# Edge work moved into attention, one-hot rows moved three blocks, feed-forward weights split by ScalarE and VectorE

### What does this kernel compute?

```python
xn = layernorm(x)                                  # x: 1024 x 512
x = x + gnn(xn, edge_index, ...) + mix(xn, ...)    # two branches
x = x + experts(layernorm(x))
...
def mix(x):                                        # 2 layers
    h = layernorm(x) * s1 + b1
    q, k, v = heads(h @ Wq + bq), heads(h @ Wk + bk), heads(h @ Wv + bv)
    x = x + linear_attention(softmax_kernel(q), softmax_kernel(k), v) @ Wo + bo
    h2 = layernorm(x) * s2 + b2
    x = x + gelu(h2 @ W1 + c1) @ W2 + c2           # 512 -> 2048 -> 512
...
def graph_conv(h):                                 # 17408 edges, sorted by dst
    agg = segment_sum(h[src], dst, num_segments=1024)
    return agg @ W_rel.T + b_rel + h @ W_root.T
```

### What was edited?

The feed-forward weights (numbers 5 to 14 of a layer, without 14 in layer 0) are no longer split by GpSimd: behind fixed blocks ScalarE casts a piece to the high part and VectorE subtracts the low part. The one-hot rows of window n are made behind blocks 4+7n to 7+7n (before: 1+7n to 4+7n), and the window is counted behind block 10+7n (before: 6+7n). The three steps of the edge work stand ahead of the context of the first three head pairs in the attention of layer 0, and the maximum over partitions follows that of pair 1. In the graph branch, the root products of two blocks run ahead of the waits, the adjacency is waited for in halves, and the largest edge count is taken two tiles earlier.

```diff
-BAND = len(BLOCK_NO) // (NW // LAYERS) - 1
+FIRST_PART, BAND = KT, len(BLOCK_NO) // (NW // LAYERS) - 1
 def window_behind(block):
-    n, place = divmod(BLOCK_NO[block], BAND)
-    return n if place == BAND - 1 and n < NW // LAYERS else None
+    n, place = divmod(BLOCK_NO[block] - FIRST_PART, BAND)
+    return n if place == BAND - 1 and 0 <= n < NW // LAYERS else None
 def hot_part(block):
-    n, place = divmod(BLOCK_NO[block], BAND)
-    return (n, place - 1) if 1 <= place <= 4 and n < NW // LAYERS else None
+    n, place = divmod(BLOCK_NO[block] - FIRST_PART, BAND)
+    return (n, place) if place < 4 and 0 <= n < NW // LAYERS else None
+WEIGHT_BEHIND = [{5: 1, 6: 3, 7: 6, 8: 9, 9: 17, 10: 25, 11: 33, 12: 49, 13: 57},
+                 {5: 1, 6: 3, 7: 6, 8: 9, 9: 17, 10: 25, 11: 33, 12: 41, 13: 49, 14: 57}]
+def weight_part(L, block):
+    n, j = WEIGHT_PLACES[L].get(BLOCK_NO[block], (None, None))
+    return n, j
...
 # TensorE, graph branch
-            pe.wait_ge(adj_in, 32)
-            pe.wait_ge(most_loaded, 1)
-            largest = pe.value_load(most_i[0:1, 0:1], min_val=0, max_val=E_TOT)
+                        if (h, m) != (0, 1):
+                            root_part(h, m, range(KT - 1), True)
+                        if (h, m) == (0, 0):
+                            root_part(0, 1, range(KT - 1), True)
+                            pe.wait_ge(v_empty, L * NT + done(GV + NT - 1))
+                            if L == 0:
+                                pe.wait_ge(most_loaded, 1)
+                                largest = pe.value_load(most_i[0:1, 0:1], min_val=0, max_val=E_TOT)
+                        if m == 0 and L == 0:
+                            pe.wait_ge(adj_in[h], 16)
...
 # ScalarE, behind the evacuation of a block
+                def high_part(block):
+                    n, j = weight_part(L, block)
...
+                    act.wait_ge(w_in[j], s * 16 + 16)
+                    hold(act)
+                    nc.scalar.activation(Whi[:, slot_number(L, n), 2 * j:2 * j + 2, :]...,
+                                         stage[:, j, :], ACT.Copy).then_inc(w_high, 1)
...
 # GpSimd
+            for w in range(NW):
+                pool.sem_inc(more_ready[w], FIELD)
+                pool.sem_inc(more_used[w], FIELD)
...
+                    if pair == 1 and L == 0:
+                        pool.wait_ge(span_ready, 1)
+                        nc.gpsimd.partition_all_reduce(block_all[:]..., block_p[:]..., P, RMAX).then_inc(span_all, 1)
                 load(4, ("a", QK_ORDER[-1]))
-                if L == 0:
-                    pool.wait_ge(span_ready, 1)
-                    nc.gpsimd.partition_all_reduce(block_all[:]..., block_p[:]..., P, RMAX).then_inc(span_all, 1)
                 both_halves(L * 4, LN_MIX)
-                pool.wait_ge(split, L * NS + done(MIX_SPLIT[("n2", H - 1, KT - 1)]))
-                load(5, ("a", ("ddq", STEPS - 1, 1)))
-                load(6, ("a", ("ddq", STEPS - 1, 1)))
-                load(7, ("v", ("wo", NT - 1)))
-                for n, (kind, c) in zip(range(8, 15), [FFN_ORDER[i] for i in (0, 1, 2, 3, *LATE_USERS[L])]):
-                    load(n, ("a", ("f", c, KT - 1, H - 1)) if kind == "f" else ("v", ("g", c, NT - 1)))
                 if L < LAYERS - 1:
                     both_halves(L * 4, LN_MIX + 2)
+                    load(14, slot_user(L, 14))
...
 # VectorE
+                    if what == "ctx" and L == 0 and g < 3:
+                        (blocks, keys, bounds)[g]()
...
-                            bounds()
+                            dve.wait_ge(bounds_ready, 1)
...
+                def low_part(block):
+                    n, j = weight_part(L, block)
...
+                    dve.wait_ge(w_high, s * PIECES + (j + 1))
+                    nc.vector.tensor_tensor(lo, stage[:, j, :], hi.bitcast(f32), ALU.subtract).then_inc(w_split, 1)
...
-                    if L == 0 and t in (1, 2):
-                        (blocks if t == 1 else keys)()
...
                                 split_t(name, fT[c % 2], *name[2:])
                                 one_hots(name)
+                                low_part(name)
...
             for t in range(NT):
                 take_p(t, GV + t, 0, t + 1)
-            dve.wait_ge(most_all, 1)
-            nc.vector.tensor_copy(most_i[:], most[:]).then_inc(most_loaded, 1)
+                if t == NT - 3:
+                    dve.wait_ge(most_all, 1)
+                    nc.vector.tensor_copy(most_i[:], most[:]).then_inc(most_loaded, 1)
```

More of the change, by code:

```diff
@@ L67, with ffn_sequence @@
 BLOCK_NO = numbered([block for product in FFN_ORDER for block in ffn_blocks(*product)])
-BAND = len(BLOCK_NO) // (NW // LAYERS) - 1
+FIRST_PART, BAND = KT, len(BLOCK_NO) // (NW // LAYERS) - 1
 def window_behind(block):
-    n, place = divmod(BLOCK_NO[block], BAND)
-    return n if place == BAND - 1 and n < NW // LAYERS else None
+    n, place = divmod(BLOCK_NO[block] - FIRST_PART, BAND)
+    return n if place == BAND - 1 and 0 <= n < NW // LAYERS else None
 def hot_part(block):
-    n, place = divmod(BLOCK_NO[block], BAND)
-    return (n, place - 1) if 1 <= place <= 4 and n < NW // LAYERS else None
-def ffn_ring_a():
+    n, place = divmod(BLOCK_NO[block] - FIRST_PART, BAND)
+    return (n, place) if place < 4 and 0 <= n < NW // LAYERS else None
+WEIGHT_BEHIND = [{5: 1, 6: 3, 7: 6, 8: 9, 9: 17, 10: 25, 11: 33, 12: 49, 13: 57},
+                 {5: 1, 6: 3, 7: 6, 8: 9, 9: 17, 10: 25, 11: 33, 12: 41, 13: 49, 14: 57}]
+WEIGHT_PLACES = [{place + j: (n, j) for n, place in places.items() for j in range(PIECES)} for places in WEIGHT_BEHIND]
+LATE_USERS = [(5, 6, 4), (4, 5, 6)]
+def weight_part(L, block):
+    n, j = WEIGHT_PLACES[L].get(BLOCK_NO[block], (None, None))
+    return n, j
+def ffn_sequence():
     yield from F0_ORDER[:KT]
@@ L87, in ffn_ring_a @@
         for block in F0_ORDER[KT:] if (kind, c) == ("f", 0) else ffn_blocks(kind, c):
-            if block[0] != "g":
-                yield block
+            yield block
             if block[0] != "n2" and window_behind(block) is not None:
                 yield "win", window_behind(block)
+def ffn_ring_a():
+    return [block for block in ffn_sequence() if block[0] != "g"]
 LATER_A = (
@@ L97 @@
     + [("o", h, k) for h in range(H) for k in range(KT)]
-    + list(ffn_ring_a())
+    + ffn_ring_a()
 )
@@ L151, with slot_user, slot_number @@
 NV = len(MIX_V)
+def slot_user(L, n):
+    if n < 7:
+        return "a", ("ddq", STEPS - 1, 1)
+    if n == 7:
+        return "v", ("wo", NT - 1)
+    kind, c = FFN_ORDER[n - 8 if n < 12 else LATE_USERS[L][n - 12]]
+    return ("a", ("f", c, KT - 1, H - 1)) if kind == "f" else ("v", ("g", c, NT - 1))
+def slot_number(L, n):
+    if n < 12:
+        return SLOT_OF[W_NAMES[n]]
+    return ([SLOT_OF[name] for name in W_NAMES[:3]] if L == 0 else [0, 1, 2])[n - 12]
 assert all(len(jobs) % BANKS == 0 for jobs in A_JOBS) and NV % BANKS == 0
@@ L349, in build @@
         most_ready, most_all, most_loaded = sem("most_ready"), sem("most_all"), sem("most_loaded")
-        adj_stored, adj_in = [sem("adj_stored0"), sem("adj_stored1")], sem("adj_in")
+        adj_stored, adj_in = [sem("adj_stored0"), sem("adj_stored1")], [sem("adj_in0"), sem("adj_in1")]
         gate_in, gate_exp = sem("gate_in"), sem("gate_exp")
@@ L689, in _, with root_part @@
                 into_nat(slot_of(0), hT, t, bank_v(GV + t)).then_inc(v_full, 1)
-            pe.wait_ge(adj_in, 32)
-            pe.wait_ge(most_loaded, 1)
-            largest = pe.value_load(most_i[0:1, 0:1], min_val=0, max_val=E_TOT)
             for L in range(LAYERS):
                 w0 = L * (GNN_SLOTS * PIECES)
+                def root_part(h, m, blocks, first):
+                    ps = bank_a(GA + h * KT + m, L * 16) if first else psA[:, (GA + h * KT + m) % BANKS, :]
+                    for k in blocks:
+                        last = mm3(ps, weight(1, k, nodes(m)), part(hT, k, half(h)), k == 0, k == KT - 1)
+                    return last
                 pe.wait_ge(w_split, w0 + (W_GNN + 2) * PIECES)
@@ L700, in _ @@
                     for m in range(KT):
[L701 to L704, removed]
+                        if (h, m) != (0, 1):
[8 more added lines that the diff above has]
+                            pe.wait_ge(adj_in[h], 16)
+                        ps = psA[:, (GA + h * KT + m) % BANKS, :]
                         with pe.If(largest <= 4096):
@@ L714, in _ @@
                                                      start=False, stop=False)
-                        mm3(ps, weight(1, KT - 1, nodes(m)), part(hT, KT - 1, half(h)), False,
-                            True).then_inc(a_full, 1)
+                        root_part(h, m, [KT - 1], False).then_inc(a_full, 1)
                 if L < LAYERS - 1:
@@ L949, in take_window @@
                     act.dma_start(adj_d[:, :, w * WIN:(w + 1) * WIN], adj_win[w % 2][:]).then_inc(adj_stored[w % 2], 16)
-                for name in ffn_ring_a():
```

(81 more changed lines are left out.)

### What does the profiler show before the change?

How to read it: one execution, slowest core, us unless ns; L and a number is a source line. 1 busy time by engine, 2 the same in 40 slices (tenths; PEclk the granted TensorE clock), 3 DMA queues, 4 the chain that set the end, 5 groups by cost and what they waited for, 6 DMA issues and landing times.

```text
span 1270.0 us, 15550 instructions
## 1 busy us (share of the span) xinstructions
PE 1128.6 (89%) x5680; PEld 909.7 (72%) x5696; DVE 822.0 (65%) x1601; ACT 308.9 (24%) x576; POOL 301.2 (24%) x206
## 2 busy tenths in 40 slices
PE   4989899975899998988889995999999998998795
PEld 3766899864677777766889974777778787887432
DVE  6587777668788456486777679796743037219656
ACT  4346434221101101146334321211100011011212
POOL 4230102005333024200102006322232215001316
PEclk8989999988899999999998997999999999999797
DMA  6300101002212013000101003121256101001001
GB/s 207 133 34 1 34 1 35 5 1 67 80 46 75 17 43 104 0 1 1 34 1 35 1 5 100 53 73 51 54 205 205 34 9 59 1 1 31 1 0 67
DMA packets 34797, 60.39 MB, mean 48 GB/s; under 512 B 19456, under 2 KB 20416, under 8 KB 34080
## 3 DMA queue, kind: packets, MB, share of 16 engines
q1 hardware_dynamic: 12352, 40.23, 9.7%
q10 hardware_dynamic: 22368, 19.11, 4.8%
HBM read 48.85 MB, written 10.49 MB: 47 GB/s over the span
## 4 chain that ended last, share of the span: by engine, by line
PE 68%; DVE 22%; issue 4%; ACT 2%; POOL 1%; DMA 0%; DVEq 0%; POOLq 0%; ACTq 0%
PE ps_v L457 7%; PE ps_a L457 7%; PE ps_v L459 7%; PE ps_v L458 7%; PE ps_a L459 7%; PE ps_a L458 7%; PE ps_v L633 5%; PE ps_a L708 5%; PE ps_v L646 3%; DVE hot_key L1473 3%; PE ps_v L812 3%; DVE ht_lo L1211 2%; DVE qmax L1370 2%; PE ps_v L478 2%; PE ps_a L478 2%
## 5 line engine op out<-in xcount | busy, mean ns | idle before, releaser
L457 PE MATMUL ps_a<-ht_hi,w_hi 128*128 128x512 f32 x496 | 200.1, 404 | 11.1 <-DVE ht_lo L1211 7.6
L459 PE MATMUL ps_a<-ht_hi,w_lo 128*128 128x512 f32 x496 | 196.4, 396 | 0.0
L458 PE MATMUL ps_a<-ht_lo,w_hi 128*128 128x512 f32 x496 | 196.4, 396 | 0.0
L1041 POOL CAST w_hi<-stage 128x1024 fp32r<-128x1024 f32 x58 | 67.0, 1155 | 361.2 <-PE ps_a L459 233.6
L1043 POOL TENSOR_TENSOR w_lo<-stage,w_hi 128x1024 fp32r<-128x1024 f32 x58 | 142.8, 2463 | 32.7 <-issue 28.3
L837 ACT ACTIVATE work<-ps_a,col_sb 128x512 f32<-128x512 f32 x96 | 67.0, 719 | 276.5 <-PE ps_a L459 183.9
L457 PEld LDWEIGHTS ps_a<-ht_hi,w_hi 128*128 128x128 f32 x496 | 95.2, 192 | 36.2 <-DVE ht_lo L1211 8.5
L459 PEld LDWEIGHTS ps_a<-ht_hi,w_lo 128*128 128x128 f32 x496 | 95.0, 192 | 20.7
L458 PEld LDWEIGHTS ps_a<-ht_lo,w_hi 128*128 128x128 f32 x496 | 95.2, 192 | 20.1
L457 PE MATMUL ps_v<-w_hi,ht_hi 128*128 128x512 f32 x224 | 91.4, 408 | 17.8 <-issue 10.4
L1209 DVE CAST ht_hi<-work 128x512 fp32r<-128x512 f32 x64 | 39.4, 615 | 103.7 <-PE ps_a L459 99.8
(11 more groups left out here) (204 smaller groups left out, 2083.6 us busy)
## 6 DMA issues: line engine op xcount, KB each, us to landing
stage<-wstream SPq DMA_DIRECT2D x62, 512.0 KB, 3.6
adj_d<-adj_win ACTq DMA_DIRECT2D x16, 256.0 KB, 2.8
adj<-adj_d ACTq DMA_DIRECT2D x2, 2048.0 KB, 13.5
xt_d<-xt_hi SPq DMA_DIRECT2D x2, 1024.0 KB, 5.0
xt_d<-xt_lo SPq DMA_DIRECT2D x1, 2048.0 KB, 11.4
ht_hi<-xt_d ACTq DMA_DIRECT2D x1, 2048.0 KB, 7.8
ht_lo<-xt_d ACTq DMA_DIRECT2D x1, 2048.0 KB, 13.6
x_again<-x ACTq DMA_DIRECT2D x8, 256.0 KB, 4.1
```

Source lines behind the costliest of these rows:

```text
L457: nc.tensor.matmul(ps, left[0], right[0], start=first, stop=False)
L458: nc.tensor.matmul(ps, left[0], right[1], start=False, stop=False)
L459: return nc.tensor.matmul(ps, left[1], right[0], start=False, stop=last)
L1041: nc.gpsimd.tensor_copy(hi, stage[:, j, :]).then_inc(w_high, 1)
```

### How long did it take before?

| what | value |
|---|---|
| time, median of 3 runs | 1269.35 us (1266.45 to 1269.61) |
| profiled execution, its own time | 1271.83 us |
| span of its profile | 1270.0 us |
| TensorE (PE) busy | 1128.6 us, 89% |
| VectorE (DVE) busy | 822.0 us, 65% |
| ScalarE (ACT) busy | 308.9 us, 24% |
| GpSimd (POOL) busy | 301.2 us, 24% |
| chain that ended last | PE 68%, DVE 22%, issue 4%, ACT 2%, POOL 1% |

### Did it help?

The edit saved 4.1% of the run time.

The changed kernel takes 1216.45 us (median of 4 runs, 1215.37 to 1220.06) against 1268.28 us; the ratio is 0.9588 with a 95% interval of 0.9565 to 0.9612. The profiled execution took 1220.06 us, with a span of 1218.3 us.

A forecast was written before the change was run, and what follows sets the result against it. The prediction took TensorE to bound the kernel, held up at feed-forward starts. Gains of 20 + 15 + 7 + 2.5, about 45 us, less 2 us given back, led to 1226 us, range 1213 to 1243.

The forecast's parts named there:

- VectorE was slowed while GpSimd split weights: Start of each feed-forward part: GpSimd's weight splitting slows VectorE with one-hot rows due; about 20 and 15 us lost.
- the first stretch that the forecast counted in layer 0: Start of layer 0's feed-forward part: 25 matrix multiplies in 13 us, where the steady rate needs 5.6 us.
- the forecast's 20 us in layer 0: Start of layer 0's feed-forward part: about 20 us lost over two stretches against the steady matrix multiply rate.
- VectorE could carry the low parts: Feed-forward blocks: VectorE takes a low part of about 1.13 us per piece, at most one per 2.8 us block.
- 35 us would come back at the starts of the feed-forward parts: Starts of both feed-forward parts: most of 35 us returns, summed as 20 in layer 0 and 15 in layer 1.
- three stretches: Feed-forward starts, 13 and 22 us in layer 0, 27 us in layer 1; at steady rate 5.6, 9.0 and 11.7 us.
- the later places and the moved edge work matter as well: One-hot rows three blocks later, window four, within the 35 us; edge reduction out of layer 0's layer norm, 7 us.
- 7 us at the layer norm of layer 0: Layer norm of layer 0: edge reduction leaves, removing 7.15 us of issue ahead of GpSimd's reciprocal deviation; counted as 7.
- 2.5 us for the largest count: The largest count is read earlier, which removes a wait of 2.5 us.
- 2 us given back: Attention and layer boundary: 2 us subtracted for edge work inside attention and the last GpSimd load.
- The strongest way to a slower kernel: First 16 blocks: VectorE stays slow, stalls TensorE 15 us more per layer, gains fail; near 1290 us; slower: 0.03.

### Why was the prediction right, and where it was too small?

I predicted 1226 us (range 1213 to 1243); measured were 1216.45 us, a ratio of 0.9588. The main cause of the gain: GpSimd no longer splits weights beside VectorE. While GpSimd did, four one-hot rows took 6.2 us in the kernel before instead of 1.14 us in the changed one, so the rows of the first window came late and TensorE stood still. The feed-forward parts (from the second reciprocal deviation of the layer norm ahead of them to the last residual tile in layer 0, and to the first tile of the graph branch in layer 1) fell from 430.0 to 386.9 us together. With the weights alone given back to GpSimd they rose by 30.8 us again and the kernel took 1244.69 us; a VectorE cast of 0.42 us then took up to 2.6 us. With the old places of rows and windows given back as well the parts rose by another 6.6 us, and the remaining 5.7 us belong to the edge work. The Trainium skill, "SBUF — State Buffer", section "Who interferes with whom", says that VectorE shares a port pair with GpSimd, that casts and scalar operations in two-port modes and subtractions with two inputs in SBUF contend with GpSimd instructions that read SBUF, and that whoever issues second is blocked until the other's instruction ends. This case's traces agree: with the weights given back, VectorE's delayed casts end 0.28 to 0.29 us behind the end of a GpSimd instruction.

- That VectorE was slowed while GpSimd split weights, and TensorE lost its time to that: right for most of the loss. Spare GpSimd work on a scratch that nobody reads, added to the changed kernel, lengthened the feed-forward parts by 7.4 us. It fails for the first stretch that the forecast counted in layer 0 (287 to 300 us, about 7 us lost): GpSimd is busy there for 1.26 us and begins its first weight piece only at 298.65 us. TensorE stood for 6.9 us, to 298.51 us, because VectorE made the splits that it needed behind the last step of the edge work. With the edge work moved, the graph branch changed and nothing else, that wait was 1.1 us and the part of layer 0 6.5 us shorter. So about 6 of the forecast's 20 us in layer 0 came back by the edge work and not by GpSimd's silence.
- That VectorE could carry the low parts: right. A low part takes 1.22 us there (1.13 in the forecast), and VectorE is busy for 39 us less in the whole kernel.
- That 35 us would come back at the starts of the feed-forward parts: the term that was mis-sized. It was 43.1 us, 24.9 in layer 0 and 18.2 in layer 1. The sum counted three stretches and took the others for full. The loss ran on: in the kernel before, the windows of layer 0 followed one another at 23.1, 22.1, 21.3 and 22.5 us before they settled at 21.25 us; in the changed kernel it is 21.1 to 21.25 us from the first on. In the two layers this is about 7 us, and what is left for the starts is about 21 and 15 us, close to the 20 and 15 us forecast. Of the periods between windows, the first was slow by the clock (in layer 0 TensorE was busy for 23.03 of 23.10 us, at a granted clock of 0.92); in the second and the fourth TensorE waited again at the window, 1.0 and 1.3 us.
- That the later places and the moved edge work matter as well: little beside the weights. With the old places given back and all else as changed, the parts grew by 3.7 us. With the edge work and the graph branch changed and nothing else, they fell by 5.7 us. The shares are not additive: with the weights on GpSimd the later places are worth 6.6 us (424.3 to 417.7 us).
- 7 us at the layer norm of layer 0: measured 7.2 us, and 7.0 us with the edge work and graph branch alone. 2.5 us for the largest count: that wait of TensorE is gone, and the graph branch with what follows took 2.8 us less. In the other runs with the same graph branch it took 1.1 to 3.7 us less, so this term is borne out to about a microsecond.
- 2 us given back: net 1.4 us, but of other parts. The edge work in attention cost next to nothing (0.2 us up to the last but one query maximum of layer 0). The pause at the layer boundary grew from 4.6 to 10.3 us, because weight 14 was split by GpSimd beside the four splits that TensorE waits for; with that split moved ahead the pause was 4.8 us. The rest of the stretch between the two feed-forward parts ran about 4.5 us shorter in the profiled execution, which hid most of it.
- The strongest way to a slower kernel, VectorE keeping its slow rate under the added low parts: it did not come about, since the rate depended on GpSimd. In the first 16 blocks TensorE waits for nothing over 0.6 us.

Left open: the attention stretch of one and the same code differs by up to 8.5 us between the profiled executions (249.4 to 257.9 us from the last residual tile of layer 0 to the second deviation of layer 1), once what weight 14 adds to the pause is set aside. The granted clock differs with it, 0.99 in the shortest and 0.94 in the longest, and TensorE's busy time by 9.6 us; why the clock was granted otherwise is not shown.

### What carries over to other kernels?

When VectorE is full in a stretch, compare the mean time of one of its instructions there with the same instruction elsewhere, and look at what GpSimd runs beside it: work that looks free on GpSimd can cost VectorE the length of every GpSimd instruction. Move it to an engine that does not hold VectorE up, even to VectorE itself, or put it where VectorE's results are not awaited. When a stall is summed from stretches, follow it until the rhythm of the loop has settled.

### What did the runs show of the hardware?

The delay follows the length of the GpSimd instruction, not the size of the VectorE one: beside a subtraction of 128x1024 a VectorE operation on 8 elements a partition took 2.36 us, against 0.17 us in the changed kernel. In four kernels (before, changed, weights given back, edge work and graph branch alone) every one of the 64 such VectorE casts of 128x512 that took over 0.6 us instead of 0.42 ends 0.28 to 0.29 us behind the end of a GpSimd instruction. From 278 to 306 us the mean VectorE cast of a block was 1.70 us beside full weight pieces, 0.655 us beside GpSimd instructions of a quarter of the size, and 0.422 us with GpSimd silent. TensorE's granted clock was 0.73 and 0.74 in the two stretches with the longest stalls of the kernel before and 1.00 in the same stages of the changed kernel, where it was busy for 22.00 of 22 and 26.49 of 27 us. Those are means of two levels: in steps of 2 us the kernel before shows 0.50 (1.2 GHz) from 298 to 302 us, behind the pause of 6.9 us, 1.00 (2.4 GHz) from 304 to 312 us, 0.50 again from 314 to 326 us, behind and between the two waits at the first window, and 1.00 from 328 us on, after it had been busy since 322 us.
